# Six-stage transformer chain: convolution matrix written out in DRAM, gate and normalisation moved between engines

## The diff under test

Several edits together. (1) The gate is made by quarters inside the cross-attention; the tail of the cross-attention is issued between the first products of the experts. (2) Expert outputs share a PSUM bank in pairs. (3) The encoder turns its residuals after the first query product, and POOL adds their bias behind the expansion of the queries. (4) While the encoder runs, 112 DMAs write the convolution's matrix out in DRAM in token order. (5) VectorE takes the statistics of block 5's normalisation before its attention, POOL applies it during the attention. (6) No flips: the rows after modulation are the stationary operand, and ten slots instead of eight hold taps. (7) In the feed-forward POOL adds a second bias to the residual, and VectorE one bias less.

```diff
+        t_more = sb("t_more", [T, 2, TD, T], pool=s4b)
-        x_r = sb("x_r", [T, D, B], pool=s4b)
...
+            def gate(q):
+                bank = xat_claim(pe, "gate", q)
+                pe.wait_ge(xf_ready, 8 + KC * (q + 1))
+                for i in range(QB):
+                    b = q * QB + i
+                    for k in range(KC):
+                        last = pe.matmul(bank[0:T, i * E8:(i + 1) * E8], XF[:, k, b * T:(b + 1) * T],
+                                         moe_small[:, k * E8:(k + 1) * E8], start=(k == 0), stop=(k == KC - 1))
+                last.then_inc(gate_ready, 1)
...
             for i in range(NQ * E8 + 1):
                 if i < NQ * E8:
                     hidden(i)
+                tail(i)
                 if i >= 1:
                     outputs(i - 1)
...
+        def kernel_rows(sp):
+            k = dr["k_pad"]
+            sp.wait_ge(k_stored, 16)
+            for t in range(T):
+                lags = bass.AP(tensor=k.tensor, offset=k.offset + T - t, ap=[[2 * T, D], [1, T]])
+                sp.dma_start(dr["k_full"][t], lags).then_inc(k_stored, 16)
...
             for layer in range(1, LAYERS):
+                if layer == 2:
+                    kernel_rows(sp)
...
+                if k == 0:
+                    turn_residuals()
...
-            for r in range(ROUNDS):
+            def first_bias(r):
                 pool.wait_ge(xg0_copied, XG_0 + r + 1)
                 pool.tensor_tensor(xg[:, 2 * r:2 * r + 2, :], xg0[:, 2 * r:2 * r + 2, :], enc_row(0, "bo"),
                                    ALU.add).then_inc(xg_biased, 1)
...
+                for r in ((0, 1), (2, 3), (4, 5, 6))[k] if k < 3 else ():
+                    first_bias(r)
...
         def toeplitz(j):
-            k = dr["k_pad"]
-            return bass.AP(tensor=k.tensor, offset=k.offset + j * TD * 2 * T + 1,
-                           ap=[[1, T], [2 * T, TD], [1, T]])
+            return dr["k_full"][:, j * TD:(j + 1) * TD, :]
...
-                if b >= 3 and b % 2 == 1:
-                    i = (b - 3) // 2
-                    pe.wait_ge(x2_ready, 2 * i + 2)
-                    pe.matmul(ps[2 + i % 4][0:T, :], flip, x2[:, 2 * i:2 * i + 2, :].rearrange("t b d -> t (b d)"),
-                              start=True, stop=True).then_inc(conv_ready, 1)
+            film(0, 0, fi_used, fi_ready)
+            film(1, 0, fi_used, fi_ready)
+            attend(B - 1)
+            film(2, 0, fi_used, fi_ready)
+            gather(B - 1)
+            film(3, 0, fi_used, fi_ready)
+            values(NQ - 1)
+            for b in range(4, B):
+                film(b, 0, fi_used, fi_ready)
+            pe.wait_ge(x2_ready, B)
...
-                    wide = 2 if d + 1 < D else 1
-                    last = pe.matmul(ps[2 + j % 4][32 * g:32 * g + B * wide, slot * T:(slot + 1) * T],
-                                     x_r[:, d:d + wide, :].rearrange("t d b -> t (d b)"), t_slots[j % SLOTS_T][:, i, :],
-                                     start=True, stop=True)
+                    last = pe.matmul(ps[2 + j % 4][32 * g:32 * g + B, slot * T:(slot + 1) * T],
+                                     x2[:, :, d], t_slots[j % SLOTS_T][:, i, :], start=True, stop=True)
...
+            for b in range(B):
+                g, i = XN_AT[b]
+                dve.wait_ge(x2_affine, g + 1)
+                if b == B // 2:
+                    dve.wait_ge(m_used, len(M_AT))
+                    link(dve.memset(PS[:, 2:6, 0:4 * T], 0.0))
+                modulate(b, xn_rows[g][:, i, :], fi_ready, fi_used, "bf_in").then_inc(x2_ready, 1)
...
-                link(dve.tensor_tensor(xs, xs, e_row4("b_out"), ALU.add))
...
+            for b in range(B):
+                k = jobs["pool"] - (b % QB > 0)
+                g, i = XN_AT[b]
+                last = pool.tensor_scalar(xn_rows[g][:, i, :], XA[0:T, b, :], ln_mv[0:T, k % 4, b % QB, 0:1],
+                                          ln_rs[0:T, k % 4, b % QB:b % QB + 1], ALU.subtract, ALU.mult)
...
+                pool.tensor_tensor(x, x, e_row4("b2"), ALU.add)
+                pool.tensor_tensor(xa, xa, e_row4("b_out"), ALU.add).then_inc(x2_b2, 1)
```

More of the change, by code:

```diff
@@ L185, in build @@
             for a in (wb[:, :, :].rearrange("p k d -> p (k d)"), wc[:, 6144:8192], flat_d[:, 0:TD * T],
-                      flat_d[:, TD * T:2 * TD * T])]
+                      flat_d[:, TD * T:2 * TD * T])] + [t_more[:, j, :, :] for j in range(2)]
         SLOTS_T = len(t_slots)
@@ L808, in slot_uses, with tail_use @@
                 uses.append(("xt", 2 * (b // QB) - 2 + (at == 4)))
-            if at == 6 and b == B:
-                uses += [("xt", 2 * NQ - 2), ("xt", 2 * NQ - 1)]
-            return uses
-        SLOTS = range(-8, PAIRS + 8)
-        XAT_USES = [("q", i) for i in range(4)] + [u for n in SLOTS for u in slot_uses(n)]
+            if at == 6 and b > QB and b % QB == 2:
+                uses.append(("gate", b // QB - 1))
+            return uses
+        def tail_use(i):
+            if i < NQ * E8 and i % E8 == 0:
+                return "gt", i // E8
+            return {1: ("rs", B - 1), 2: ("sum", B - 1), 3: ("wo", B - 1), 5: ("xt", 2 * NQ - 2),
+                    6: ("xt", 2 * NQ - 1), 7: ("gate", NQ - 1)}.get(i)
+        SLOTS = range(-8, PAIRS)
+        XAT_USES = ([("q", i) for i in range(4)] + [u for n in SLOTS for u in slot_uses(n)]
+                    + [tail_use(i) for i in range(NQ * E8) if tail_use(i)])
         XAT_AT = {u: i for i, u in enumerate(XAT_USES)}
         XAT_FREED = {"q": (q_copied, 0), "max": (max_added, 0), "rs": (rs_done, RS_0),
-                     "sum": (divided, 0), "wo": (wo_added, 0), "xt": (xf_ready, 8), "x1": (xf_ready, 6)}
+                     "sum": (divided, 0), "wo": (wo_added, 0), "xt": (xf_ready, 8), "x1": (xf_ready, 6),
+                     "gate": (gate_added, 0), "gt": (gt_copied, 0)}
         def xat_bank(kind, i):
@@ L938, in turn_residual, with turn_gate, tail @@
                 last.then_inc(xt_ready, 1)
-            shared = {"q": queries, "max": turn_max, "sum": spread_sums, "rs": turn_sums, "wo": project,
-                      "xt": turn_residual, "x1": turn_input}
+            def gate(q):
+                bank = xat_claim(pe, "gate", q)
+                pe.wait_ge(xf_ready, 8 + KC * (q + 1))
+                if q == 0:
+                    pe.wait_ge(gate_loaded, 32)
+                for i in range(QB):
[4 more added lines that the diff above has]
+                last.then_inc(gate_ready, 1)
+            def turn_gate(q):
+                bank = xat_claim(pe, "gt", q)
+                pe.wait_ge(gate_done, q + 1)
+                for i in range(QB):
+                    last = pe.transpose(bank[0:E8, i * T:(i + 1) * T], gate_w[0:T, q * QB + i, :], ident[0:T, 0:T])
+                last.then_inc(gt_ready, 1)
+            shared = {"q": queries, "max": turn_max, "sum": spread_sums, "rs": turn_sums, "wo": project,
+                      "xt": turn_residual, "x1": turn_input, "gate": gate, "gt": turn_gate}
+            def tail(i):
+                if i == 0:
+                    weigh(PAIRS // 2 - 1)
+                if tail_use(i):
+                    kind, j = tail_use(i)
+                    shared[kind](j)
             for i in range(4):
@@ L960, in xat_pe @@
                     weigh((n - 3) // 2)
+            return tail
         def xat_act(act):
@@ L990, in xat_act, with tail @@
                         act.copy(XF[:, i, TOK - QT:TOK], xat_bank("x1", i)[:, 0:QT]).then_inc(xf_ready, 1)
[L991 to L996, removed]
+                if n % 8 == 1 and n >= 8:
+                    copy_heads(n // 8 - 1)
                 for kind, i in uses:
                     if kind == "xt":
-                        q, c = divmod(i, KC)
-                        act.wait_ge(xt_ready, NQ - 1 + KC + i + 1)
-                        act.copy(XF[:, c, q * QT:(q + 1) * QT], xat_bank("xt", i)[:, 0:QT]).then_inc(xf_ready, 1)
+                        copy_residual(i)
+            def tail(i):
+                if i == 0:
+                    copy_heads(B - 1)
+                if tail_use(i):
+                    kind, j = tail_use(i)
+                    if kind == "xt":
+                        copy_residual(j)
+                    elif kind == "gt":
+                        copy_gate(j)
+            return tail
         def xat_dve(dve, link):
@@ new lines, in add_row, with best_two @@
+            def add_row(b):
+                dve.wait_ge(wo_ready, b + 1)
+                if b == 0:
+                    dve.wait_ge(res_biased, 8)
+                dve.tensor_tensor(XA[0:T, b, :], xat_bank("wo", b)[0:T, 0:D], XA[0:T, b, :], ALU.add)\
+                    .then_inc(wo_added, 1)
+            def best_two(q):
+                dve.wait_ge(gate_ready, q + 1)
+                dve.tensor_tensor(gate_s[0:T, :, 0:E8],
+                                  xat_bank("gate", q)[0:T, 0:QB * E8].rearrange("p (b e) -> p b e", e=E8),
```

(126 more changed lines are left out.)

180 lines of the change are left out of this document (94 added, 86 removed).

## The program it belongs to

```python
# block 2: cross-attention, 16 heads, 375 keys; block 3: experts, top 2 of 8
scores = xf @ W_gate + b_gate
topk_val, topk_idx = jax.lax.top_k(scores, TOP_K)
w = jnp.einsum('nk,nke->ne', topk_val, onehot)
h = jax.nn.relu(jnp.einsum('nd,edh->neh', xf, W1) + b1)
y = jnp.einsum('neh,ehd->ned', h, W2) + b2
out = jnp.einsum('ned,ne->nd', y, w)
# block 4: four encoder layers (windowed attention, feed-forward)
# block 5: top-32 cross-attention, then
c_t = jnp.einsum('btg,bgd->btd', attn_mean, V)
x = layernorm(x_text, g_norm_in, b_norm_in)
scale_in, shift_in = jnp.split(c_t @ W_film_in + b_film_in, 2, axis=-1)
x = x * (1.0 + mod_gate * scale_in) + mod_gate * shift_in
y = s4d(x, ...)          # causal convolution over the 112 tokens, one kernel per feature
xt = x_text + y * (1.0 + mod_gate * scale_out) + mod_gate * shift_out
h = gelu(layernorm(xt, g_ffn, b_ffn) @ W1 + b1) @ W2 + b2
out = layernorm(xt + h, g_norm_out, b_norm_out)
# block 6: three cycles of a coupling network
```

## Where the time went without the edit

| | us |
|---|---|
| time, median of 3 runs (range) | 2531.08 (2530.32 to 2533.37) |
| profiled execution, its own time | 2530.24 |
| its span | 2528.4 |
| PE busy | 2141.5 (85%) |
| DVE busy | 1547.5 (61%) |
| POOL busy | 772.8 (31%) |
| ACT busy | 708.1 (28%) |
| chain that ended last: PE, DVE, POOL | 62%, 22%, 6% |

### One profiled run, no edit

The page is one execution under the profiler, slowest core; times in us unless marked ns, Lnnn a source line. Parts: engine busy times, 40 slices in busy tenths (PEclk is TensorE's granted clock), DMA queues, the critical chain, the costliest instruction groups (busy, mean ns, idle before and its releaser), DMA issues.

```text
span 2528.4 us, 37624 instructions
## 1 busy us (share of the span) xinstructions
PE 2141.5 (85%) x15316; PEld 1493.9 (59%) x15316; DVE 1547.5 (61%) x3090; ACT 708.1 (28%) x1355; POOL 772.8 (31%) x707
## 2 busy tenths in 40 slices
PE   7888889999799978999999999887667775869886
PEld 2333457777566657878788787775445453336532
DVE  7998845555233325555656565575499896636546
ACT  6544333333112112222222222221222221211132
POOL 3334259876000034433444334332200001201101
PEclk8777789998699989999999999998767676879988
DMA  4212272221100010001001001000421111220001
GB/s 146 86 52 92 87 155 71 59 67 39 54 1 1 1 80 1 1 2 65 1 1 65 1 1 49 1 1 1 106 65 37 28 28 31 48 56 1 0 1 29
DMA packets 63597, 101.68 MB, mean 40 GB/s; under 512 B 32361, under 2 KB 56930, under 8 KB 62210
## 3 DMA queue, kind: packets, MB, share of 16 engines
q1 hardware_dynamic: 63426, 99.28, 13.8%
HBM read 78.77 MB, written 20.50 MB: 39 GB/s over the span
## 4 chain that ended last, share of the span: by engine, by line
PE 62%; DVE 22%; POOL 6%; ACT 3%; issue 3%; SPq 2%; DMA 2%; POOLq 0%; DVEq 0%; ACTq 0%
PE PS L1404 8%; PE PS L1420 8%; PE PS L1158 4%; DVE top L2158 4%; PE PS L1137 3%; DVE w_s L2167 3%; PE PS L1321 3%; PE PS L2043 2%; DVE ln_st L265 2%; PE PS L871 2%; PE PS L858 2%; PE PS L1349 2%; PE PS L1379 2%; PE PS L1431 2%; PE PS L404 2%
## 5 line engine op out<-in xcount | busy, mean ns | idle before, releaser
L284 POOL TENSOR_SCALAR ln_ve<-ln_mv 128x2 f32<-128x2 f32 (+1 forms) x91 | 20.9, 229 | 1309.4 <-DVE ln_mv L268 1309.3
L1596 DVE TENSOR_TENSOR p_x<-PS,cols 128x1024 f32<-128x1024 f32 x112 | 129.3, 1216 | 148.0 <-PE PS L1366 147.9
L1658 POOL TENSOR_TENSOR q_x<-q_f,cols 128x2048 f32<-128x2048 f32 x56 | 208.7, 3746 | 7.7 <-ACT q_f L1516 7.7
L1016 DVE TENSOR_REDUCE XD<-PS 112x2 f32<-112x750 f32 x128 | 120.1, 940 | 112.1 <-PE PS L858 111.9
L1224 DVE SCALAR_TENSOR_TENSOR XA<-PS,gate_w,XA 112x256 f32<-112x256 f32 x128 | 61.9, 484 | 133.7 <-PE PS L1158 133.7
L1928 PE MATMUL PS<-dg,e_p 112*125 112x112 f32 x384 | 82.5, 409 | 70.3 <-ACT dg L2111 70.3
L452 PE MATMUL PS<-bc_parts,ident 96*128 96x448 bf16 x256 | 106.0, 518 | 42.2 <-DVE st_h L686 28.9
L858 PE MATMUL PS<-enc_w,q_s 32*112 32x375 f32 x512 | 132.6, 544 | 4.7 <-DVE XD L1016 4.7
L984 ACT ACTIVATE e_t<-PS 125x672 f32<-125x672 f32 x128 | 93.5, 731 | 152.2 <-PE PS L871 152.2
L1486 ACT ACTIVATE wb<-PS,cols 128x256 f32<-128x256 f32 x224 | 90.8, 472 | 140.1 <-PE PS L1404 140.1
L1928 PEld LDWEIGHTS PS<-dg,e_p 112*125 112x125 f32 x384 | 79.3, 321 | 82.4 <-issue 82.4
(11 more groups left out here) (352 smaller groups left out, 4749.7 us busy)
## 6 DMA issues: line engine op xcount, KB each, us to landing
v_all_scratch<-v_st SPq DMA_DIRECT2D x16, 750.0 KB
v_t<-v_all_scratch SPq DMA_DIRECT2D x16, 750.0 KB
t_ring<-k_scratch SPq DMA_DIRECT2D x8, 784.0 KB, 11.9
enc_w<-in_enc_w SPq DMA_DIRECT2D x2, 3072.0 KB, 11.0
wc<-in_enc_w SPq DMA_DIRECT2D x2, 3072.0 KB, 11.5
k_all_scratch<-k_st SPq DMA_DIRECT2D x16, 375.0 KB
enc_w<-k_all_scratch SPq DMA_DIRECT2D x64, 93.8 KB, 3.6
ctx_k<-in_ctx SPq DMA_DIRECT2D x16, 281.2 KB
```

Source lines behind the costliest of these rows:

```text
L1016: dve.tensor_reduce(nm_w[0:T, g % 4, 64 * half + 16:64 * half + 49:32], PS[0:T, 2 * half:2 * half + 2, 0:S2], AX.X, ALU.max, negate=True). ...
L1596: last = dve.tensor_tensor(p_x[:, m, :, :, :], ps[1][:, m * P:(m + 1) * P].rearrange("p (h i) -> p h i", i=16).unsqueeze(2) .to_broadcast( ...
L1658: last = pool.tensor_tensor(q_x[:, c, :, :].rearrange("p t (h i) -> p t h i", i=16), q_f[:, k % 2, c, :].rearrange("p (t i) -> p t i", i=1 ...
```

## A guess before measuring

The prediction took the kernel as one chain through six stages, each joint judged by what ends last there. Its terms, 17 + 6 + 41 + 6 + 2 - 4 = 68 us, gave 2463 us, 8 times in 10 between 2448 and 2486.

## Timing with the edit

New time over old: 0.9561, so faster.

| | before | after |
|---|---|---|
| time, median (range), us | 2532.22 (2530.32 to 2536.31) | 2421.94 (2417.03 to 2425.73) |
| span of the profiled execution, us | 2528.4 | 2415.2 |
| ratio, 95% interval | | 0.9561 (0.954 to 0.9583) |

What follows compares the result with a forecast made beforehand.

Steps and rivals of the forecast that it cites:

- Cross-attention to experts: Last value product to first expert product, 40.4 us with some 23 us of TensorE work: only idle time goes, 17 us gained.
- Experts to encoder: POOL's 8.75 us of first biases go behind the expansion; first query product made after loaded rows, some 2 us: 6 us gained.
- The joint before the convolution: From 2116 to 2198 us: normalisation moves to POOL under the attention, flips and copies vanish, 41 us stay: 41 us gained.
- The convolution: Of its 38 us, waits for transfers go through 7 KB pieces from the token-order matrix and ten slots: 6 us gained.
- The forecast's fear: Slower case, 0.05: 112 building copies at some 5 us apiece queue ahead of the third layer's weights, giving about 2615 us.
- The feed-forward: At the end of the kernel, one vector operation less per quarter: 2 us gained.
- POOL's work beside block 5's attention: About 35 us of POOL work beside the attention, which VectorE sets: 4 us allowed for stalls, as a loss.

## Afterwards

### Why the prediction was too small

The kernel became 110 us faster (2532.2 to 2421.9), where 68 us were forecast. The main cause of the outcome: at the joints between stages, and at one place in each quarter of two stages, TensorE no longer stands idle while it waits for VectorE and POOL, and its clock stays up. The largest parts are the normalisation taken out of the joint before the convolution (27 us) and VectorE's earlier start there (18 us), the tail of the cross-attention put between expert products (21 us), the later normalisation of the cross-attention's rows (18 us), and a POOL addition moved away from VectorE in the feed-forward (most of 12 us). Half of the 42 us that the forecast missed lie in the cross-attention and its joint to the experts, a quarter in the feed-forward.

**Cross-attention to experts, forecast 17 us, measured 38.7 (5.7 + 33.0).** This is the step that failed. The forecast took TensorE as nearly full inside the attention, and its 23 us of work in the tail as merely moved at the old price, so that only 17 us of idle time were gained. Both parts were wrong, the first by more.

Inside the attention the forecast had no gain. But the kernel before lost time there: VectorE, about to normalise a quarter's rows, waited for POOL's reciprocal root three times, 6.8 us in all, with the score maxima standing behind it; in the 5 us around the end of the longest, from 440 to 445 us, TensorE was busy for 0.01 us, and the granted clock was 0.71 there and 0.60 in the next 5 us. The change applies the rows later, and 1.9 us of such waits are left. With the rows applied at once again the waits came to 6.9 us, the stretch of the score products took 298.0 us instead of 279.8, and the kernel 17.2 us more. So this edit, which the forecast put at nothing, is worth 18.2 us. Against it stand the three gates made inside the attention: 12.5 us (298.0 against 285.5, not tested alone), where the forecast had moved some 9 us there (three quarters of the gate's 12.1).

The work of the tail ran at the lower of TensorE's two levels, 1.2 GHz, for most of the time: from 651.4 to 691.8 us the granted clock was 0.62, with TensorE busy 24 of 40 us; the same steps between expert products run at 1.00, that is 2.4 GHz, and take half. The whole gate before, 64 instructions in 12.13 us, ran at 0.19 us each; by quarters it is 16 in 1.49 us, 0.093 us each. The Trainium skill names the two levels in "TensorE: Matmul & The Clock Gate", section "What's actually happening"; the two lengths of the gate product agree. With the tail put ahead of the experts again the last projection took 3.52 us instead of 1.89 and a quarter of the gate 3.13 instead of 1.65, and the stretch from the last score product to the encoder was 20.8 us longer, of which TensorE idled only 10.2; the whole kernel took 15.7 us more. From the last score product to the end of the experts' products 33.0 us were gained, where the forecast's terms give some 26 (40.4 less the 14 us of work that it left there; an estimate). So the 22 us that this step was short are 18 for the later rows and 7 for the price of the tail's work, less 3 for the dearer gates.

**Experts to encoder, forecast 6 us, measured 5.3.** The biases went behind the expansion as expected. Not tested alone.

**The joint before the convolution, forecast 41 us, measured 45.4.** Right in mechanism: VectorE and POOL took turns there. With the normalisation alone put back behind the attention the joint took 63.8 us instead of 36.6; the remaining 18.2 us are put down to the start ahead of the last values product, for which VectorE had waited 18.6 us. The 4.4 us beyond the forecast go with the clock, full in the joint where it had been 0.74 (not tested alone). That flips and copies were part of the chain is not borne out: from the first statistics to the convolution it took 63.4 us with them and 63.8 without, the normalisation being behind the attention in both.

**The convolution, forecast 6 us, measured 8.9.** Right in sign, half wrong in reason. The forecast gave it to the end of the waits for transfers, by long pieces from the matrix in DRAM and by ten slots. The waits are gone: 5.6 us before, in four waits; the changed kernel shows none, and 1.7 us of idle time before one of the new slots, with nothing on record that ended it. But the long pieces have no part in it: with pieces of 448 bytes again the convolution took 27.5 us, as with 7 KB (27.6), at the same rate and without any wait for a tap. The Trainium skill puts the smallest transfer for full rate at 512 bytes ("DMA: Bandwidth & Descriptors", section "Specifications"). The shorter pieces did take more of the DMA engines' time, 0.82 against 0.62, but no run here shows a longer convolution from it. What is left as cause of the vanished waits is that four more taps are loaded under the joint where there were two; this is inferred. The other half is the clock, 1.00 instead of 0.81: TensorE's 576 products took 24.7 us instead of 29.3. The 112 copies that build the matrix cost nothing that shows: the stretch from the encoder to the last attention weights is 1141.0 us, 1140.3 before. The forecast's fear that they would hold up the third layer's weights at 5 us apiece did not come true: all were issued within 84 us, by 968 us, and those weights were asked for at 1122.8 us.

**The feed-forward, forecast 2 us, measured 12.3, and 1.5 behind it.** The second step that failed: the forecast counted one addition less per quarter at the end, 2 us in all, and had no wait in its sum. In truth TensorE waited once per quarter for the normalised result of the quarter before. With the bias back on VectorE and POOL's addition back in its place the feed-forward took 171.7 us as before; with only VectorE's addition back a quarter took 36.2 us, 35.5 without it and 40 with both. So most of it is POOL's addition, which stood beside VectorE's last four subtractions: 3.41 us instead of 1.39, all of it in the first, which began 0.06 us after POOL's addition of 2.34 us and ended 0.15 us after it. The Trainium skill describes this in "SBUF — State Buffer", section "SBUF: two separate sides", as an exclusive lock on the port pair that VectorE and GpSimd share, held for a whole instruction; the trace agrees.

**POOL's work beside block 5's attention, allowed 4 us, measured 0.7 at most.** POOL was busy 50 us there, the stretch kept its length, 306.1 us before and after, and from batch to batch it took 18.4 us in both. The operations that fill VectorE there, the maxima and replacements, kept their 0.54 us.

### What to carry to other kernels

When steps are moved from a joint into a stage that keeps TensorE busy, count their own duration as well as the idle time: look at the granted clock of the joint first, and where it is near half, a moved step may take half as long. But a moved step can also cost more than its length in the new place, as the gates did until the rows were applied later: look in a stage that seems full for the points where TensorE stands still. Price a removed or moved vector operation by the wait that it feeds, once for each round, and look for what the other engine does beside it; the place of an operation can be worth more than its length. A transfer's piece length is worth nothing where the loads are already hidden.

### What the runs showed of the hardware

Around a wait of 3.83 us of VectorE for POOL, with TensorE busy 2.1 and 2.0 us in two stretches of 5 us, the granted clock was 1.00 in the first, 0.51 in the second and 0.81 in the 5 us after; with three such waits, 6.9 us in all, the stretch of the score products was 18.2 us longer than with one of 1.9 us. Maximum and replace operations of the top-32 search (VectorE, 112x375) took 0.54 us with and without POOL beside them, while beside a POOL addition a product and an addition of two on-chip operands (112x256) took 2.07 and 2.45 us instead of 0.42, and the first of four subtractions of a mean 2.43 us instead of 0.41. The DMA engines moved 178 GB/s in pieces of 448 bytes and 177 GB/s in pieces of 7 KB in the convolution, at 0.82 and 0.62 of their time.
